# Attention kernel: the row-maximum search in two halves of TensorE's rows

**Profile.** The page is one execution under the profiler, slowest core; times in us unless marked ns, Lnnn a source line. Parts: engine busy times, 40 slices in busy tenths (PEclk is TensorE's granted clock), DMA queues, the critical chain, the costliest instruction groups (busy, mean ns, idle before and its releaser), DMA issues.

```text
span 3888.7 us, 66118 instructions
## 1 busy us (share of the span) xinstructions
PE 3558.3 (92%) x15304; PEld 2625.1 (68%) x15304; DVE 3134.9 (81%) x5103; ACT 2822.7 (73%) x5185; POOL 3014.0 (78%) x2308
## 2 busy tenths in 40 slices
PE   6999999998999989998899989999899999999974
PEld 5777667666777667776677766777667776677642
DVE  6999588886988769886798858998588896888843
ACT  4888678786877858777687767877677776777841
POOL 2999678884988939888598876988668895788942
PEclk9999999999999989999999999999999999999986
DMA  4000110003222142222322223222232223122278
GB/s 127 5 12 5 60 52 17 17 8 114 59 61 71 58 127 71 67 70 60 104 71 70 71 69 99 71 70 68 77 107 71 61 59 120 47 69 71 65 214 264
DMA packets 210700, 289.80 MB, mean 75 GB/s; under 512 B 78512, under 2 KB 79024, under 8 KB 210352
## 3 DMA queue, kind: packets, MB, share of 16 engines
q1 hardware_dynamic: 210352, 286.31, 24.5%
HBM read 185.60 MB, written 83.89 MB: 69 GB/s over the span
## 4 chain that ended last, share of the span: by engine, by line
PE 45%; DVE 21%; issue 18%; POOL 7%; ACT 4%; DMA 2%; DVEq 1%; ACTq 0%; POOLq 0%; SPq 0%
DVE total_bank L742 10%; PE score_bank L918 6%; POOL probs_low L440 6%; DVE tile_max L690 6%; PE sum_bank L1036 6%; PE score_bank L920 5%; PE sum_bank L1030 5%; PE max_bank L853 5%; PE score_bank L883 5%; PE side_bank L883 3%; PE side_bank L971 2%; DVE total_bank L736 2%; ACT probs_high L553 2%; ACT probs L550 2%; PE side_bank L871 1%
## 5 line engine op out<-in xcount | busy, mean ns | idle before, releaser
L440 POOL TENSOR_TENSOR probs_low<-probs,probs_high 128x512 fp32r<-128x512 f32 x2048 | 2618.5, 1307 | 335.1 <-PE sum_bank L1036 164.5
L550 ACT ACTIVATE probs<-score_bank 128x512 f32<-128x512 f32 x2048 | 1233.8, 602 | 549.4 <-PE score_bank L920 364.3
L690 DVE TENSOR_REDUCE tile_max<-max_bank 128x1 f32<-128x512 f32 (+1 forms) x1920 | 1286.2, 681 | 254.4 <-PE max_bank L853 219.9
L742 DVE TENSOR_TENSOR total_bank<-total_bank,probs 128x512 f32<-128x512 f32 x1856 | 1280.1, 690 | 93.5 <-ACT probs L550 71.2
L553 ACT ACTIVATE probs_high<-score_bank 128x512 fp32r<-128x512 f32 x2048 | 1230.1, 601 | 0.0
L918 PE MATMUL score_bank<-queries,keys_high 128*128 (+1 forms) x2048 | 848.0, 414 | 51.7 <-ACT probs_high L553 39.4
L1036 PE MATMUL sum_bank<-probs_low,values 128*128 128x512 f32 x2048 | 842.8, 412 | 38.7 <-POOL probs_low L440 29.8
L853 PE MATMUL max_bank<-keys_high,search_q 128*128 128x512 f32 x1792 | 796.8, 445 | 47.8 <-DVE tile_max L690 44.5
L1030 PE MATMUL sum_bank<-probs_high,values 128*128 128x512 f32 x2048 | 816.6, 399 | 4.1 <-ACT sums_t L534 2.2
L920 PE MATMUL score_bank<-queries_shift,keys_low 128*128 (+1 forms) x2048 | 816.5, 399 | 0.0
L1036 PEld LDWEIGHTS sum_bank<-probs_low,values 128*128 128x128 f32 x2048 | 385.9, 188 | 234.3 <-POOL probs_low L440 158.8
(11 more groups left out here) (162 smaller groups left out, 3472.8 us busy)
## 6 DMA issues: line engine op xcount, KB each, us to landing
x_in<-in_x SPq DMA_DIRECT2D x64, 1024.0 KB, 5.5
resid<-in_x SPq DMA_DIRECT2D x56, 1024.0 KB, 5.6
out<-resid SPq DMA_DIRECT2D x56, 1024.0 KB, 4.2
search_q<-queries SPq DMA_DIRECT2D x64, 256.0 KB, 3.2
lat_in<-lat_scratch SPq DMA_DIRECT2D x120, 128.0 KB, 3.1
mix_in<-lat_scratch SPq DMA_DIRECT2D x112, 128.0 KB, 3.2
mix_in<-clat_scratch SPq DMA_DIRECT2D x112, 128.0 KB, 3.3
lat_scratch<-lat_out SPq DMA_DIRECT2D x64, 128.0 KB, 2.0
```

Of the source, the lines that this page charges most:

```text
L440: nc.gpsimd.tensor_tensor(probs_low[:, t % NL, :], probs[:, t % NE, :], raw(probs_high[:, t % NE, :]), ALU.subtract).then_inc(probs_low_re ...
L550: nc.scalar.activation(probs[:, t % NE, :], score_bank[t % 2][:, :], ACT.Exp).then_inc(probs_ready, 1)
L690: nc.vector.reduce_max(out, searched[:, :], AX.X).then_inc(max_taken, 1)
L742: nc.vector.tensor_tensor(total[:, :] if t == KEYTILES - 1 else total_bank[:, :], total_bank[:, :], probs[:, t % NE, :], ALU.add).then_inc ...
```

**Timings so far.**

| | before |
|---|---|
| time, median of 2 runs | 3883.91 us (3881.74 to 3886.09) |
| span of the profiled execution | 3888.7 us |
| PE busy | 3558.3 us (92%), 15304 matmuls |
| DVE busy | 3134.9 us (81%) |
| POOL busy | 3014.0 us (78%) |
| ACT busy | 2822.7 us (73%) |
| PE's share of the chain that ended last | 45% |
| DVE's share of it | 21% |

**Computes.**

```python
# x: (8, 512, 64, 64) float32; LATENT = 64 channels; HW = 4096 pixels
th = conv1x1(x, w_theta); ph = conv1x1(x, w_phi); g = conv1x1(x, w_g)   # (8, 64, 4096) each
score = softmax(einsum('bcn,bcm->bnm', th, ph), axis=-1)                # 4096 x 4096 per image
lat = einsum('bnm,bcm->bnc', score, g)                                  # then reshaped to (8, 64, 64, 64)
sa_out = gamma_sa * conv1x1(lat, w_o) + x
# a second, small attention of sa_out's latents against 256 concepts
out = gamma_moca * conv1x1(lat2, w_o) + sa_out
```

**Modification.** Two neighbouring sub-blocks of queries are searched by two matmuls that each use 64 rows of the array: the even one rows 0 to 63, the odd one rows 64 to 127. For this, `search_q` holds the rounded queries in both halves (but for block 0, whose search still uses 128 rows with the low part in the lower half), loaded by two DMAs of half the size. The low part of the queries takes no part in the search of the other blocks. Both matmuls of a pair stand together at the start of a step, behind one wait; before, a second search of a step stood between the two sum matmuls. `SEARCHED` is rounded up to even numbers.

```diff
--- before.py
+++ after.py
@@ -24,7 +24,7 @@
 SEARCHES = BLOCKS * SUBS
 
 SHIFT_STEP = 27
-SEARCHED = [min(SEARCHES, -(-(t + 1) * SEARCHES // 26)) for t in range(KEYTILES)]
+SEARCHED = [min(SEARCHES, 2 * (-(-(t + 1) * SEARCHES // (2 * 26)))) for t in range(KEYTILES)]
 SETUP_STEPS = 6
 
 FIRST = 1
@@ -270,8 +270,11 @@
                 sp.dma_start(x_in[:, slot, :, :], src).then_inc(x_loaded[slot], 16)
 
             def load_search_q(b, j, parity):
-                sp.dma_start(raw(search_q[:, parity, :]), raw(queries_flat[:, q_cols(b, j)]))\
-                  .then_inc(search_q_loaded[parity], 16)
+
+                for half, part in ((0, 0), (64, 64 if j == 0 else 0)):
+                    sp.dma_start(raw(search_q[half:half + 64, parity, :]),
+                                 raw(queries_flat[part:part + 64, q_cols(b, j)]))\
+                      .then_inc(search_q_loaded[parity], 16)
 
             sp.dma_start(ident[:, :], consts).then_inc(consts_in, 16)
 
@@ -846,13 +849,14 @@
                 mm(first_search_bank[s][:, :], search_q[:, 0, s * PART:(s + 1) * PART], keys_high[:, block_cols(j)],
                    start=True, stop=True).then_inc(max_ready, 1)
 
-            def search(kb, parity, i):
-
-                entry = kb * SEARCHES + i
-                pe.wait_ge(max_taken, entry - 1 + SEARCH_BANKS)
-                mm(max_bank[i % 2][:, :], search_q[:, parity, (i % SUBS) * PART:(i % SUBS + 1) * PART],
-                   keys_high[:, (i // SUBS) * BLOCK:(i // SUBS + 1) * BLOCK], start=True, stop=True)\
-                    .then_inc(max_ready, 1)
+            def search_pair(kb, parity, first):
+
+                pe.wait_ge(max_taken, kb * SEARCHES + first + SEARCH_BANKS)
+                for i in (first, first + 1):
+                    half = slice(64 * (i % 2), 64 * (i % 2) + 64)
+                    mm(max_bank[i % 2][:, :], search_q[half, parity, (i % SUBS) * PART:(i % SUBS + 1) * PART],
+                       keys_high[half, (i // SUBS) * BLOCK:(i // SUBS + 1) * BLOCK], start=True, stop=True)\
+                        .then_inc(max_ready, 1)
 
             def shift_row(kb):
 
@@ -896,7 +900,7 @@
                     if not isinstance(b, int) or b > 1:
                         pe.wait_ge(clat_ready, (b - 1) * BLOCKS + FIRST)
                 else:
-                    pe.wait_ge(search_q_loaded[0], 16 * (b * (BLOCKS // 2) + 1))
+                    pe.wait_ge(search_q_loaded[0], 32 * (b * (BLOCKS // 2) + 1))
                     first_search(b, j - 1, 0)
                 if not (isinstance(kb, int) and kb == 0):
                     pe.wait_ge(g_copied, kb)
@@ -1010,9 +1014,10 @@
 
                     if not last:
                         if t == 0:
-                            pe.wait_ge(search_q_loaded[1 - parity], 16 * (b * (BLOCKS // 2) + (j + 1) // 2 + 1))
-                        if done < SEARCHED[t]:
-                            search(kb + 1, 1 - parity, done)
+                            pe.wait_ge(search_q_loaded[1 - parity], 32 * (b * (BLOCKS // 2) + (j + 1) // 2 + 1))
+                        for first_of_two in range(done, SEARCHED[t], 2):
+                            search_pair(kb + 1, 1 - parity, first_of_two)
+                        done = SEARCHED[t]
                         if t == SHIFT_STEP:
                             shift_row(kb + 1)
                     ahead = t + LEAD
@@ -1028,10 +1033,6 @@
                         pe.wait_ge(sums_copied, kb + FIRST)
                     pe.wait_ge(probs_high_ready, n + 1)
                     mm(sum_bank[:, :], values[:, t, :], probs_high[:, t % NE, :], start=t == 0, stop=False)
-                    if not last:
-                        for i in range(done + 1, SEARCHED[t]):
-                            search(kb + 1, 1 - parity, i)
-                        done = SEARCHED[t]
                     pe.wait_ge(probs_low_ready, n + 1)
                     mm(sum_bank[:, :], values[:, t, :], probs_low[:, t % NL, :],
                        start=False, stop=t == KEYTILES - 1).then_inc(probs_used, 1)
```

**Forecast.** No engine bounds all of it; the chain passes through VectorE early in a block, TensorE late. 1.3 - 0.65 - 0.3 = about 0.35 us per block, times 56 blocks, saves 20 us: 3865 us, range 3790 to 3965.

**Outcome.** The kernel now needs 4.0% more time.

| | before | after |
|---|---|---|
| time, median | 3883.91 us | 4041.11 us (4038.57 to 4043.65) |
| ratio to before | | 1.0403 (95% interval 1.0381 to 1.0426) |
| span of the profiled execution | 3888.7 us | 4036.7 us |
| PE busy, matmuls | 3558.3 us, 15304 | 3634.8 us, 15304 |
| DVE busy | 3134.9 us | 3160.3 us |

The change made the kernel 4.0% slower, by 157 us. The count of matmuls is the same, and VectorE and GpSimd have the same work as before; the time is in how TensorE gets through its instructions and in what it waits for.

The account below looks back on a forecast made before the run.

Parts of the forecast that it names:

- If the two matmuls of a pair truly overlap, a pair costs one step of 0.23 us: Search matmuls on TensorE: 16 overlapping pairs replace 32 searches, so TensorE issues 3.7 us less per block.
- The way to the slower side that I gave one chance in four: TensorE empties itself around each pair: 0.55 us instead of 0.46, block about 1.7 us longer, 3980 us; chance one in four.
- TensorE stands more often behind the two reductions of the pair before ... 0.3 us per block: TensorE's wait before a pair: both banks must be emptied, where a single search needed one; costs 0.3 us per block.
- Halving them takes away 1.3 us at most: Searches hold 5.2% of the chain, 2.6 us of 50; halving them saves at most 1.3 us per block.
- GpSimd as the next limit, keeping half of the gain: GpSimd, busy 45.65 of 50 us, has little room and keeps about half the gain, 0.65 us per block.
- The loads of the queries: The two half-size loads of the queries were claimed to be off the path; no size was given.

**Why the prediction was wrong.**

I forecast 3865 us, with a range of 3790 to 3965 us; the kernel took 4041 us, outside the range on the slow side.

**The main cause is that the change pays for a halved search twice: with a switch of the array at each visit, and with a rougher pace between TensorE and VectorE.** About half of the 157 us is each. With the same pairs over all 128 rows the kernel took 3964 us, 82 us over the 3882 us that the kernel before took beside it; the 64-row halves bring it to 4041 us, 77 us more. Part of these 77 us is time at a lower granted clock (mean 0.960 against 0.966): in blocks of queries at full clock the halves cost 1.0 us each, about 54 us over 56 blocks.

*"If the two matmuls of a pair truly overlap, a pair costs one step of 0.23 us": this step failed.* They do overlap: with both in the same half, a pair took 0.66 us instead of 0.43, and the kernel 4176 us, so the overlap gives 135 us back. But a pair takes 0.43 us, and the 128-row matmul behind it takes another 0.43 us instead of 0.23. Together that is 0.86 us, where two 128-row searches and the score behind them take 0.70 us. The weight loads of 0.19 us, which otherwise start every 0.23 us under the matmul before, stop for 0.36 us ahead of the 64-row pair and for 0.24 us behind it. A single 64-row search pays the same 0.2 us in and 0.2 us out: with the kernel before searching one by one over 64 rows, 32 visits per block, the time was 4448 us. So each of the 16 visits per block takes 0.86 us instead of 0.70: it costs about 0.4 us and wins back 0.23 us. That is 16 x 0.16 = 2.6 us per block more TensorE time, 143 us over 56 blocks, of which no more than 77 us reached the end.

The Trainium skill, "TensorEngine Tiling (Array Packing)", Key Properties, says that different tiles can work in parallel and that changing the tiling mode drains TensorE. The trace agrees with the first (0.43 against 0.66 us for the pair) and is what the second would lead one to expect (about 0.2 us at each change). That the late loads are due to a drain is the page's account; the runs show the time, not the cause inside the array.

*The way to the slower side that I gave one chance in four was right in kind.* It had TensorE empty itself going into and out of a pair, for 3980 us. It put a pair at 0.55 us against 0.46, from a matmul's record being 0.16 us longer than its step; measured by the same count (the pair and what the matmul behind it loses) it is 0.43 + 0.20 = 0.63 us. Its time for the switch came out near all the same, partly by luck: 16 x 0.09 us over 56 blocks is 81 us, and 77 us were measured, because not all of TensorE's lost time reached the end. Its 3980 us fell short by the next point.

*"TensorE stands more often behind the two reductions of the pair before ... 0.3 us per block": mis-sized.* This was to be the price of one wait for both banks of a pair. The pairing measured 82 us, 1.5 us per block, five times that. It has two parts that I did not tell apart. One I left out of the sum: the rounded table, which gives 16 of 26 steps two searches and the rest none. With it alone the kernel before took 3951 us, 69 us more, and TensorE's wait for VectorE to empty a bank rose from 44.5 to 109.6 us. The other is the joint wait: giving each search of the 128-row pairs its own wait brought 3964 to 3925 us, and the matmuls' wait for the banks from 122.8 to 45.1 us. The two are not independent: with the rounded table and the second search in its old place, the joint wait cost 98 us and not 39.

*"Halving them takes away 1.3 us at most": not tested as it stood.* I read this from the share that the searches held in the chain of waits before. No run has the overlap without the switch. With the switch in place the overlap was worth 135 us, 2.4 us per block. A share of the chain is a share of the path as it was; that with TensorE slowed more of its steps lie on the path is argued, and part of the 135 us is the clock.

*GpSimd as the next limit, keeping half of the gain: not reached.* With no time freed, the 0.65 us per block put down for it was not tested. GpSimd was busy 44.39 us of a stretch of 50, where it was 45.65 before.

*The loads of the queries:* I had them off the path. The half-size loads land in 2.9 us instead of 3.2 us for the whole one. TensorE's waits for them, eight in all, one ahead of each image's first search, sum up to 34.1 us where they were 29.7; that is small against the 157 us. They were not changed alone.

What stays open: why an uneven table costs 69 us is read from TensorE's wait (65 us more), not from a run that changes VectorE's pace alone; that VectorE falls behind in the steps with two reductions and cannot use the free steps after them is argued. With each search of a 128-row pair waiting for its own bank the matmuls' wait is back at 45.1 us and the kernel still took 43 us more than before; the weight loads ahead of the searches waited 219.6 us for VectorE, and 142.2 us before. Whether that is the 43 us is not shown. How the 77 us divide between the switch itself and the lower clock is open too.

**What to carry to other kernels.**

Here half-array matmuls between full-height ones lost. Each visit between full-height matmuls cost about 0.4 us and the overlap of two 512-column matmuls gave 0.23 us, so by these numbers a visit needs at least two overlapped pairs to pay; that is an estimate, and no run here had so long a visit. Look at the weight loads ahead of and behind such a visit: here they no longer ran under the matmul before. And compare the granted clock over the whole span, not in one stretch: stretches at 1.00 hid a difference that the means show (0.966 with the 128-row pairs, 0.960 in the changed kernel).

Where two engines hand two buffers back and forth, the pace counts as well as the amount of work: here doubling up the work of a step cost 69 us with the same work in all, and waiting for both buffers at once another 39 or 98 us, by where the second search stood. Both can be tried alone, with the full-height matmuls, before the new form is built.

**What the runs showed of the hardware.**

- Two matmuls in rows 0 to 63 and 64 to 127, into different banks, overlap: the pair took 0.43 us, as long as a single one, against 0.66 us in the same half.
- Going from 128-row to 64-row matmuls and back costs about 0.2 us each way, whether one or two matmuls stand between (0.42 + 0.43 us for a single one, 0.43 + 0.43 us for a pair), and the profile puts it down to "issue", not to a wait.
- Two 64-row matmuls in the same half follow each other at the usual step: the second added 0.23 us.
- At a granted clock of 0.50 a 128-row step of 512 columns took 0.43 us, at 1.00 it took 0.23 us; a 64-row pair and the 128-row matmul behind it took 0.72 us each, at 1.00 they took 0.43 us each.
